# Moving the norms of a mixing stage from VectorE to ScalarE, and two GpSimd passes to VectorE

### What is the reference?

```python
xn = _layernorm(x)
x = x + attn(xn) + ffn(xn)
# attn, per token row
h = layer_norm(x, ln1_g, ln1_b);  hh = time_shift(h)
k, v, r = ((h*m + hh*(1-m)) @ W.T for m, W in ((tm_mk, Wk), (tm_mv, Wv), (tm_mr, Wr)))
x = x + sigmoid(r) * wkv(k, v) @ Wo.T
h = layer_norm(x, ln2_g, ln2_b);  hh = time_shift(h)
kv = silu((h*cm_mk + hh*(1-cm_mk)) @ Wkey.T) @ Wval.T
x = x + sigmoid((h*cm_mr + hh*(1-cm_mr)) @ Wcr.T) * kv
# ffn: out += w_e * ((silu(x @ w1[e].T) * (x @ w3[e].T)) @ w2[e].T), w_e from the top two logits
```

### Which lines change?

The two inner norms go from VectorE (subtract the mean, multiply by rstd) to ScalarE (scale by rstd, add a bias), and GpSimd computes the bias, minus mean times rstd, in two small passes. The two passes that add x1 to xx and that take the low half of MR go from GpSimd to VectorE. The three-element scale steps of the expert weights read constant tiles as second operands instead of immediates, and the double shift becomes two. TensorE transposes the first norm's output ahead of keys 0 and 1, and ScalarE's order follows.

```diff
             def shift_of(k, n):                                    # gpsimd, new
+                pool.tensor_scalar(nmr[k][:], mv[k][:, :, 0:1].rearrange("p a b -> p (a b)"), -1.0, None,
+                                   ALU.mult).then_inc(*m_neg[k].one)
+                pool.wait_ge(*m_neg[k].at(n))
+                pool.wait_ge(*m_rstd[k].at(n))
+                pool.tensor_tensor(nmr[k][:], nmr[k][:], rstd[k][:], ALU.mult).then_inc(*m_shift[k].one)
...
@@ gpsimd, mix_pool
                     rstd_of(0, m_mv[0], m_eps[0], m_rstd[0], p + 2)
+                    shift_of(0, p + 2)
...
                     rstd_of(1, m_mv[1], m_eps[1], m_rstd[1], p + 1)
+                    shift_of(1, p + 1)
...
-                if there(p):
-                    pool.wait_ge(*m_ldx[u].at(s + 1))
-                    pool.wait_ge(*m_x1.at(p + 1))
-                    pool.tensor_tensor(xx[u][:], xx[u][:], xn[u][:], ALU.add).then_inc(*m_acc.one)
...
-                if there(p + 1) and not first and not second:
-                    low_pool(MR, p + 1, flo[0], fhi[0])
@@ scalar, mix_act
+            def normal(k, src, n):
+                act.wait_ge(*m_shift[k].at(n))
+                for j in range(BJ):
+                    last = act.activation(hn[:, j, :], src[:, j, :], ACT.Identity, scale=rstd[k][:, j:j + 1],
+                                          bias=nmr[k][:, j:j + 1])
+                last.then_inc(*m_hn[k].one)
...
+                if there(p + 1):
+                    act.wait_ge(*m_tp[1].at(p))
+                    normal(0, xn[1 - u], p + 2)
                 if there(p - 1):
                     act.wait_ge(*m_cr.at(p))
                     act.wait_ge(*m_u.at(p - 1))
                     act.activation(tc[:], ps[:, 6:8, :], ACT.Tanh, scale=0.5).then_inc(*m_tc.one)
+                if there(p + 1):
+                    turned(0, ht, p + 1, 1 - u, 2, LG1, LB1)
                 keys(0, 1)
-                if there(p + 1):
-                    turned(0, ht, p + 1, 1 - u, 2, LG1, LB1)
+                if there(p):
+                    if there(p + 1):
+                        act.wait_ge(*m_tp[0].at(p + 2))
+                    act.wait_ge(*m_tp[1].at(p))
+                    normal(1, xn[u], p + 1)
@@ vector, mix_dve
-                if there(p + 1):
-                    dve.wait_ge(*m_tp[1].at(p))
-                    normalise(0, xn[1 - u], hn, m_rstd[0], p + 2, m_hn[0])
...
                     spread(1, xn[u], m_stats[1], m_mv[1], p + 1)
+                if there(p):
+                    dve.wait_ge(*m_ldx[u].at(s + 1))
+                    dve.tensor_tensor(xx[u][:], xx[u][:], xn[u][:], ALU.add).then_inc(*m_acc.one)
...
                 keys(0)
-                if there(p):
-                    if there(p + 1):
-                        dve.wait_ge(*m_tp[0].at(p + 2))
-                    dve.wait_ge(*m_tp[1].at(p))
-                    normalise(1, xn[u], hn, m_rstd[1], p + 1, m_hn[1])
...
-                if first or second:
+                if there(p + 1):
                     low(MR, p + 1, flo[0], fhi[0])
...
-                    dve.tensor_scalar(pw2[:], big[:], 1e-30, None, ALU.max).then_inc(*w_big.one)
+                    dve.tensor_tensor(pw2[:], big[:], tiny[:], ALU.max).then_inc(*w_big.one)
                     dve.wait_ge(*w_big.at(e + 1))
-                    dve.tensor_scalar(pw2[:].bitcast(I32), pw2[:].bitcast(I32), 24, 23, ALU.logical_shift_right,
+                    dve.tensor_tensor(pw2[:].bitcast(I32), pw2[:].bitcast(I32), by24[:],
+                                      ALU.logical_shift_right).then_inc(*w_shr.one)
+                    dve.wait_ge(*w_shr.at(e + 1))
+                    dve.tensor_tensor(pw2[:].bitcast(I32), pw2[:].bitcast(I32), by23[:],
                                       ALU.logical_shift_left).then_inc(*w_pow.one)
                     dve.wait_ge(*w_pow.at(e + 1))
-                    dve.tensor_scalar(pwi[:], pw2[:], 2.0 ** 50, None, ALU.mult).then_inc(*w_inv.one)
+                    dve.tensor_tensor(pwi[:], pw2[:], to50[:], ALU.mult).then_inc(*w_inv.one)
+                    dve.tensor_tensor(unscale[:, bass.ds(e, 1), :].rearrange("p a b -> p (a b)"), pw2[:], to50[:], ALU.mult)
                     dve.wait_ge(*w_inv.at(e + 1))
                     dve.reciprocal(scl[:], pwi[:]).then_inc(*w_scl.one)
-                    dve.tensor_copy(unscale[:, bass.ds(e, 1), :].rearrange("p a b -> p (a b)"), pwi[:])
@@ tensor, mix_pe
-                keys(0)
-                keys(1)
                 if there(p + 1):
                     pe.wait_ge(*m_hn[0].at(p + 2))
                     pe.wait_ge(*m_x1.at(p + 1))
                     turn(hn, 2).then_inc(*m_tp[0].one)
+                keys(0)
+                keys(1)
```

More of the change, by code:

```diff
@@ L70 @@
 WALL = WVAL + KQ * H
-N_CONST = 17
+N_CONST = 21
 R_EXP = (12, 24)
@@ L168, in build @@
         rstd = [tensor(f"rstd{k}", [P, BJ], F32) for k in range(2)]
+        nmr = [tensor(f"nmr{k}", [P, BJ], F32) for k in range(2)]
         big = tensor("big", [P, 3], F32)
@@ L171, in build @@
         pwi = tensor("pwi", [P, 3], F32)
+        tiny = tensor("tiny", [P, 3], F32)
+        to50 = tensor("to50", [P, 3], F32)
+        by24 = tensor("by24", [P, 3], I32)
+        by23 = tensor("by23", [P, 3], I32)
         scl = tensor("scl", [P, 3], F32)
@@ L266, in build @@
         m_st = [D(f"m_st{u}") for u in range(2)]
-        m_stats, m_mv, m_eps, m_rstd, m_hn, m_ht, m_dif = (
-            [Signal(f"{n}{k}") for k in (1, 2)] for n in ("m_stats", "m_mv", "m_eps", "m_rstd", "m_hn", "m_ht", "m_dif"))
+        m_stats, m_mv, m_eps, m_rstd, m_neg, m_shift, m_hn, m_ht, m_dif = (
+            [Signal(f"{n}{k}") for k in (1, 2)]
+            for n in ("m_stats", "m_mv", "m_eps", "m_rstd", "m_neg", "m_shift", "m_hn", "m_ht", "m_dif"))
         m_tp = [Signal(f"m_tp{k}", 2) for k in (1, 2)]
@@ L287, in build @@
                                                          Signal("w_big"), Signal("w_pow"), Signal("w_scl"))
-        w_inv = Signal("w_inv")
+        w_shr, w_inv = Signal("w_shr"), Signal("w_inv")
         w_hi, w_lo, w_st = Signal("w_hi"), Signal("w_lo"), D("w_st", 2)
@@ L481, in _ @@
         def _(pool):
-            credit(pool, m_wkv, m_acc, e_added, *(m_low[m] for m in (MV, MR, CMR, CMK)))
+            credit(pool, m_wkv, e_added, *(m_low[m] for m in (MV, CMR, CMK)))
             n_const = 0
-            for t, v in ((halfneg[:], -0.5), (id32[:], 0.0), (id16[:], 0.0), (before[:], 0.0), (ones[:], 1.0), (ones16[:], 1.0),
+            for t, v in ((tiny[:], 1e-30), (to50[:], 2.0 ** 50), (by24[:], 24), (by23[:], 23), (halfneg[:], -0.5), (id32[:], 0.0), (id16[:], 0.0), (before[:], 0.0), (ones[:], 1.0), (ones16[:], 1.0),
                          (hn[:, 0, :], 0.0), (ht[0][:, :, 0:1], 0.0), (h2t[0][:, :, 0:1], 0.0)):
@@ L510, in rstd_of, with shift_of @@
                 pool.tensor_tensor(rstd[k][:], rstd[k][:], halfneg[:], ALU.pow).then_inc(*done.one)
+            def shift_of(k, n):
+                pool.tensor_scalar(nmr[k][:], mv[k][:, :, 0:1].rearrange("p a b -> p (a b)"), -1.0, None,
[3 more added lines that the diff above has]
+                pool.tensor_tensor(nmr[k][:], nmr[k][:], rstd[k][:], ALU.mult).then_inc(*m_shift[k].one)
             with pool.Fori(0, NB // 2) as s:
@@ L708, in mix_act @@
                     act.activation(tc[:], ps[:, 6:8, :], ACT.Tanh, scale=0.5).then_inc(*m_tc.one)
-                keys(0, 1)
                 if there(p + 1):
                     turned(0, ht, p + 1, 1 - u, 2, LG1, LB1)
+                keys(0, 1)
+                if there(p):
[3 more added lines that the diff above has]
+                    normal(1, xn[u], p + 1)
                 if at_period(p, -1):
@@ L810, in _ @@
         def _(dve):
-            credit(dve, n_xn, m_delta, m_av, m_rw, m_rwlo, m_x1, m_u, m_x2, m_sklo, *m_mix.values(), m_low[MK],
+            credit(dve, n_xn, m_delta, m_av, m_rw, m_rwlo, m_x1, m_u, m_x2, m_sklo, *m_mix.values(), m_low[MK], m_low[MR], m_acc,
                    e_h, e_xtlo, e_htlo)
```

### What did one profiled run look like?

How to read it: one execution, slowest core, us unless ns; L and a number is a source line. 1 busy time by engine, 2 the same in 40 slices (tenths; PEclk the granted TensorE clock), 3 DMA queues, 4 the chain that set the end, 5 groups by cost and what they waited for, 6 DMA issues and landing times. The chain is left out here.

```text
span 897.9 us, 13931 instructions
## 1 busy us (share of the span) xinstructions
PE 735.7 (82%) x4022; PEld 542.9 (60%) x4023; DVE 575.9 (64%) x943; ACT 389.8 (43%) x599; POOL 414.9 (46%) x308
## 2 busy tenths in 40 slices
PE   3945246479888888889798898999999999999990
PEld 3944244367666666666576675666666666666560
DVE  5958897987879899898889664333333333333330
ACT  2313004247473746647475632444444444444340
POOL 3622275545343534445371321455555555555532
PEclk9956756789999999999999999999999999999996
DMA  9431000040412305050404188533333333333331
GB/s 327 171 128 70 1 1 23 0 164 1 166 46 84 128 9 196 5 187 23 166 23 140 48 337 308 124 60 59 54 56 56 56 59 58 58 58 48 57 42 23
DMA packets 41410, 81.34 MB, mean 91 GB/s; under 512 B 3904, under 2 KB 33600, under 8 KB 40096
## 3 DMA queue, kind: packets, MB, share of 16 engines
q1 hardware_dynamic: 27744, 62.28, 19.2%
q0 software_dynamic: 13632, 18.62, 12.7%
HBM read 50.48 MB, written 30.41 MB: 90 GB/s over the span
## 5 line engine op out<-in xcount | busy, mean ns | idle before, releaser
L615 POOL DMA_INDIRECT out<-yb,slot_to x71 | 112.5, 1584 | 144.2 <-issue 110.2
L1181 DVE SCALAR_TENSOR_TENSOR hh<-ps,gsc,sa 128x512 f32<-128x512 f32 x71 | 53.3, 751 | 154.0 <-ACT sa L773 154.0
L1433 PE MATMUL ps<-ew,xthi 128*128 x568 | 145.8, 379 | 2.0 <-SPq L475 1.7
L773 ACT ACTIVATE sa<-ps,unx 128x512 f32<-128x512 f32 x71 | 48.8, 688 | 148.7 <-PE ps L1433 148.7
L1453 PE MATMUL ps<-ew,hthi 128*128 x568 | 97.2, 273 | 3.0 <-DVE htlo L1188 3.0
L606 POOL DMA_INDIRECT xg<-xn_scratch,slot_from x71 | 70.9, 999 | 46.6 <-PE ps L1280 29.0
L1433 PEld LDWEIGHTS ps<-ew,xthi 128*128 128x128 f16 x568 | 55.6, 98 | 53.4 <-issue 2.4
L1305 PE MATMUL ps<-skhi,whi 128*128 128x512 f32 x128 | 54.4, 425 | 39.9 <-DVE sklo L1027 39.9
L1433 PE MATMUL ps<-ew,xtlo 128*128 x284 | 84.5, 379 | 0.0
L1188 DVE TENSOR_TENSOR htlo<-ps,hthi 128x512 f16<-128x512 f32 x71 | 49.1, 692 | 50.6 <-ACT hthi L780 50.6
L544 POOL TENSOR_TENSOR clo<-mixf_c,chi 128x1024 fp32r<-128x1024 f32 x16 | 39.5, 2470 | 86.0 <-ACT chi L682 83.8
(11 more groups left out here) (185 smaller groups left out, 1779.0 us busy)
## 6 DMA issues: line engine op xcount, KB each, us to landing
stage<-wexp_in SPq DMA_DIRECT2D x8, 1536.0 KB, 10.2
ew<-ew_scratch SPq DMA_DIRECT2D x16, 768.0 KB, 9.1
ew_scratch<-ehi SPq DMA_DIRECT2D x8, 768.0 KB, 3.3
ew_scratch<-elo SPq DMA_DIRECT2D x8, 768.0 KB, 5.4
x<-x_in SPq DMA_DIRECT2D x8, 512.0 KB, 8.1
xn_scratch<-xq SPq DMA_DIRECT2D x8, 512.0 KB, 5.4
xx<-x_in SPq DMA_DIRECT2D x8, 512.0 KB, 3.3
xn<-xn_scratch SPq DMA_DIRECT2D x8, 512.0 KB, 3.8
```

Of the source, the lines that this page charges most:

```text
L615: pool.indirect_dma_start(out=out, out_offset=rows_of(slot_to, i), in_=yb[i % YR][:], in_offset=None, compute_op=ALU.add).then_inc(*e_add.one)
L773: act.activation(sa[u][:], ps[:, 3 - 2 * u, :], ACT.Silu, scale=unx[:, bass.ds(i, 1)]).then_inc(*e_sa.one)
L1181: dve.scalar_tensor_tensor(hh[u][:], ps[:, 4 - 2 * u, :], gsc[:, bass.ds(i, 1)], sa[u][:], ALU.mult, ALU.mult).then_inc(*e_h.one)
L1433: last = pe.matmul(ps[:, bank, :], t[u][:, c * P:(c + 1) * P], ew[:, bass.ds(off + (part + w + c * F), F)], start=(c == 0 and n == 0), sto ...
```

### How long did it take before?

| what | value |
|---|---|
| median of 3 runs | 902.9 us (899.98 to 904.04) |
| the profiled execution, its time and its span | 899.66 us, 897.9 us |
| PE busy, share of the span | 735.7 us, 82% |
| DVE busy | 575.9 us, 64% |
| ACT busy | 389.8 us, 43% |
| POOL busy | 414.9 us, 46% |

### Faster or slower?

Slower: a run takes 4.9% more time than it did.

The changed kernel takes 945.45 us (median of 4 runs, 943.08 to 946.64) where the kernel before took 901.44 us: a ratio of 1.049, with a 95% interval of 1.044 to 1.054. It is slower by 44 us.

The account below looks back on a forecast made before the run. VectorE was taken as the engine the others wait for in mixing. Steady periods grow 1 to 2 us, six of them by about 10; first periods give back 5 to 8: 907 us against 901.44 before, range 890 to 923.

Parts of the forecast that it names:

- the wait that it named: Mixing stage: VectorE waits in order for the load of xx, ahead of sklo of the first keys; load some 9.6 us.
- the first value product comes 7 us late: Steady mixing period: the pass on xx runs near 350 to 351.4, so this product starts near 352 instead of 344.8.
- 5 to 6 of those 7 us come back in the rest of the period: After the first value product: matmuls start 0.23 us apart, so most of the delay is recovered; periods grow 1 to 2 us.
- 27 us in place of 33.7: Rest of a steady period after the first value product: about 27 us needed where it took 33.7.
- about 11 us of VectorE's time leave each period: Mixing stage: both norms with their waits, scale savings and two stalls go, less two added passes of 1.2 us.
- the three us expected from the scales: VectorE's scale steps in each mixing period, stretched while GpSimd runs, were to save about 3 us.
- the transposes ahead of the keys cost some 4 us, inside the same delay: TensorE, mixing period: these and the tanh behind ScalarE's norm cost some 4 us, within the value product's 7 us delay.
- the first periods give back 5 to 8 us: First mixing periods, with xx loaded early: they recover 5 to 8 us.
- The strongest way to the other side: Faster, about 889 us, if TensorE's second half closes up fully and first, VectorE-bound periods gain 8 us each; faster 0.30.

### Why was the prediction wrong?

The forecast was 907 us (890 to 923), slightly slower; the kernel took 945.45. The direction and the wait that it named were right. What failed is the recovery behind that wait, on which the small size rested: the forecast let 5 to 6 of 7 us come back in each period, and 0.9 of 9.1 came back.

**The main cause.** The change moves the pass that adds x1 to xx from GpSimd to VectorE, ahead of the first key's subtraction. The pass needs a block of x whose load can be issued only when the store from the same buffer is complete. VectorE runs its program in order and stood 58.1 us in six periods of the mixing stage (a period is the time from one block of 512 tokens to the next). With the pass alone put back on GpSimd the kernel took 904.45 us instead of 945.45; with it alone added to the kernel before, 943.33 (one run) instead of 898.41; with it kept on VectorE but behind work that comes after the load has landed, 905.62. So the wait, not the pass, makes some 40 of the 44 us. Per period, with the pass alone back on GpSimd, TensorE's first value product started 14.2 us behind the start of the period instead of 18.85, and the rest took 36.5 us instead of 39.0: the wait costs 4.7 us up to that product and 2.5 behind it. The Trainium skill (PSUM — Partial Sum Buffer, Engine vs sequencer instructions) says that VectorE's queue is strictly first in, first out; the trace agrees, with VectorE idle for 9.82 us up to 363.16, the last 3.2 of them with the inputs of the next two subtractions ready (ScalarE's copies ended at 359.9).

These rows of the kernel before are what the steps below are measured against (timelines; the period from 335.12 to 384.76):

```profile
335.12 1.21 DVE L1046 SCALAR_TENSOR_TENSOR uu<-tc,ps 128x1024 f32<-128x1024 f32 x1
...
336.55 0.99 SPq L469 DMA_DIRECT2D stage<-wexp_in  x1
...
344.83 0.50 PE L1305 MATMUL ps<-skhi,whi 128*128 128x512 f32 x1 [1.05 <-DVE sklo L1027]
...
365.22 1.48 PE L1388 MATMUL ps<-squares,ones 128*128 128x256 bf16 x12
...
377.86 0.69 DVE L1027 TENSOR_TENSOR sklo<-skf,skhi 128x512 fp32r<-128x512 f32 x1
...
384.76 1.21 DVE L1046 SCALAR_TENSOR_TENSOR uu<-tc,ps 128x1024 f32<-128x1024 f32 x1
```

**Step: the first value product comes 7 us late.** It came 9.1 us late: 18.85 us behind the start of the period (365.04 less 346.19) instead of 9.7 (344.83 less 335.12). The forecast's own figures give about 8 us: the pass at 351.9 less 0.6 to 1, then 1.2 us for the pass and 0.7 for the subtraction. The prediction let the load land earlier because VectorE, without the first norm, ends the old block earlier. It did end it 1.9 us earlier in the period, and the store was issued 4.1 us behind the start of a big load of expert weights instead of 6.1. But the next load, which waits for the end of the store, was issued 12.1 us behind that start (359.75 less 347.62) where it had been 11.9 (348.49 less 336.55). What was gained ahead of the transfer was lost in it: 8.0 us from store to load instead of 5.9.

**Step: 5 to 6 of those 7 us come back in the rest of the period. This is the step that failed.** From the first value product to the start of the next period the changed kernel took 39.0 us (404.04 less 365.04) against 39.9 before: 0.9 us came back. The forecast's 27 us in place of 33.7, up to the last subtraction, counted TensorE's matmuls at 0.23 us apart; this stretch took 32.8. Two things were missing:

- The clock, 2.4 us. Behind gaps of 5.04 and 4.68 us TensorE was granted 0.50, that is 1.2 GHz, and its matmuls started 0.43 us apart. With TensorE kept at work in those gaps by matmuls whose results are thrown away, the stretch from the first value product to the next transposes fell from 6.57 to 4.22 us, and six periods from 330.6 to 322.4 us, though VectorE waited for the load as before (57.7 us). The kernel took 933.9 us instead of 945.45; about 8 us of that lie in these periods.
- The tail, about 3.4 us. From the end of the sum of the squares to the last subtraction of a key, VectorE works on the scales, the keys and the gates without a pause: 10.8 us (387.04 to 397.83) after the change and 11.8 before. It took 10.8 as well with the gaps filled, with the pass alone back on GpSimd, and with the old order of the transposes back too, though the first value product started anywhere from 9.9 to 18.8 us into the period. So it does not shrink when TensorE comes late and could hurry. With the gaps filled the whole stretch took 30.4 us (19.6 up to the squares and 10.8 of tail): even at the full clock only 3.3 of the 6.7 us between 33.7 and 27 were there to be had.

With the half clock the stretch from the first value product to the end of the squares stayed as it was, 22.0 us against 21.9: what TensorE no longer waited there, it lost to the clock.

**Step: about 11 us of VectorE's time leave each period.** Some 9 of them were to be busy time and 2 waits. VectorE's busy time in a steady period fell from 43.5 to 38.1 us, by 5.4. Of the three us expected from the scales 1.0 came: the chain of three-element steps took 3.2 us instead of 4.2, since the first of the two shifts, now with constant tiles, took 2.39 us beside a pass of GpSimd while the second took 0.16 at the same size. The Trainium skill (SBUF — State Buffer, Who interferes with whom) states that a VectorE instruction with two inputs in SBUF contends with a GpSimd instruction that reads SBUF, and that the order of issue decides which of the two blocks; the trace agrees: GpSimd's pass ran from 389.24 to 391.65 us, and the shift that started at 389.27 ended at 391.66. The low half of MR took 2.58 us in place of 1.2, also while GpSimd worked.

**Step: the transposes ahead of the keys cost some 4 us, inside the same delay.** Right. The gap of TensorE ahead of them was 5.04 us, and with that order alone undone the kernel took 945.26 us (one run), no less. With the wait for the load gone as well, the order was worth 21 us (904.45 against 882.97).

**Step: the first periods give back 5 to 8 us.** They gave back 1.0 us. In the last of them VectorE waited 8.48 us for ScalarE's copy of the first key, in front of which ScalarE's program now has the norm, the tanh and the copy of the transposed norm.

**The strongest way to the other side** was named as 889 us if the second half closed up. With the wait and the order both undone the kernel took 882.97 us against 900.78 of the kernel before on that chip, about 2% less (ratio 0.973 to 0.988). So what is left of the change, the norms on ScalarE, the scales and the low half of MR, is worth having together; which of the three brings it, no run separates. The changed kernel hid that behind one wait.

### What carries over to other kernels?

A wait that costs nothing on one engine is moved together with the pass that has it. Before a pass goes to a busier engine, read what ended the idle time in front of it where it stands, and put it, in the new engine's order, behind work that is sure to come after that event: here this choice of place was worth some 40 us (945.45 against 905.62), and the engine nearly nothing (905.62 against 904.45). A forecast that lost time comes back later in a period needs the work of every engine in that rest, not of the waiting one alone, and the clock that TensorE is granted behind the gap.

### What did the runs show of the hardware that was not expected?

- A store of 512 KB issued 2 us earlier was not complete earlier: in two kernels, with the store issued 6.07 and 4.13 us behind a 1,536 KB load, the transfer that waits for its end was issued 11.94 and 12.13 us behind that load. Why, no run shows.
- TensorE's granted clock fell to 0.50 behind idle stretches of 5.04 and 4.68 us within a period whose mean was 0.91, and that cost about 8 us in six periods; with 14 matmuls thrown away in each gap the mean was 1.00 in three of the first five periods and 0.97 in two.
- A shift of three elements per partition, in the form with two tensors, took 2.39 us beside a GpSimd pass, and the next one 0.16 us behind that pass; before the change the form with constants took 2.32 us beside the same GpSimd pass.
